# A gated cross-attention and block-quantized FFN on Trainium2: the DMAs that add proj's bias to x wait for the landing of the last transposing DMA of x

## The chip, the cores and the metric

The kernel runs on the 8 cores of one Trainium2 chip. Each core takes 4 of the 32 batches and the whole of the weights, and no core talks to another. The metric is the device time in microseconds of the slowest core, as the median over several executions.

## The reference

```python
# x, ctx (32, 256, 512); w_fc (2048, 512); w_proj (512, 2048)
def block_quant(v, m_bits=3, bk=32):      # along the last dim, in blocks of 32
    e = floor(log2(max(|v|) of the block))
    scale = exp2(e - m_bits)
    return round(v / scale) * scale

def lowprec_linear(x, w, b):
    return einsum('bsk,nk->bsn', block_quant(x), block_quant(w)) + b

h = gelu_tanh(einsum('eth,efh->etf', layernorm(x), ctx))
x = x + tanh(g_xattn) * einsum('etf,efh->eth', h, ctx)
h = gelu(lowprec_linear(layernorm(x), w_fc, b_fc))
x = x + tanh(g_ffn) * lowprec_linear(h, w_proj, b_proj)
```

## The kernel before

A core holds 1024 tokens (4 batches of 256) in 8 tiles of 128 tokens, and the tensor x in SBUF as [128, 8, 512] in f32. It is written with five hand-ordered streams of instructions, one to an engine, that are tied by semaphores. There is no scheduler: an engine executes its list in order, and a wait at its head holds up all that is behind it.

The first half (up to about 58 us) is the first residual. For each batch, x is normalized, transposed on PE and multiplied by ctx (`scores`, `mix`), with the gelu on ACT; in the gaps PE transposes and rounds w_fc into `fcT`. The second half is the FFN. For each batch b, POOL computes the second norm's scale and shift (`rstd_2`), ACT applies them (`norm2`, into `x2n`), DVE rounds the result in blocks (`x_max`, `x_steps`, `x_int`, `x_rounded`, into `xq`, bf16), and SP issues a transposing DMA (`turn_x(b)`, line 235) from `xq` into `xqT`, SBUF to SBUF. Its semaphore is `xqT_in[b]`. SP's list has turn_x(1), turn_x(0), turn_x(2), turn_x(3); the stores of the result follow.

PE then works in two groups g of 512 tokens (batches 0 and 1, batches 2 and 3). `fc(g, t)` (line 447) computes 128 hidden units in four matmuls; fc(1, 0) waits for `xqT_in[2]` and `xqT_in[3]`. ACT takes the gelu into `hid` and the magnitudes into `habs`, DVE finds the exponent of each block (`hidden_max`, `hidden_shift`) and rounds `hid` into `hq`, and `project` (line 481) multiplies by `projT`. Between fc(1, 1) and fc(1, 2) PE runs `block_sums` (line 456), 16 matmuls that give the sums of projT, which DVE copies into `wsum` (line 940).

Several additions are made by DMAs that accumulate in SBUF, issued by POOL (GpSimd) on its software queue, q0 in the profile: `add_proj` (w_proj onto the fill in `projT`, 4 DMAs), `add_bias(g)` (line 332, the gated bias of proj onto x, 4 tiles of 128 x 512 f32, or 1 MB, each), `add_hidden` (line 321, hid onto the fill in `hq`) and `add_result`. SP's loads and transposing DMAs are on q1. Behind add_proj(2), POOL's list is:

```python
            rstd_2(3)
            add_proj(3)
            add_bias(0)
            add_hidden(1)
            add_hidden(2)
            add_hidden(3)
            add_bias(1)
            add_result(0)
```

`add_bias` waits for `bias_ready` (the bias has been multiplied by the gate) and for `x2n_ready` = 8, since ACT's norm2 must have read x before the bias is added to it. `add_hidden` waits for `hq_filled`, which DVE gives. The bias has to be in x when the first result is added (`bias_in` = 32, in `add_result(0)` and in DVE's `residual2`), near the end.

Of the kernel before, what the change touches and what calls it, by code (L numbers as in the profile page):

```python
# [13 lines left out]
B, S, D = 32 // CORES, 256, 512  # L14
# [48 lines left out]
def gated_block(nc, x_dram, cols_dram, rows_dram, g_xattn, g_ffn, fc_dram, b_fc, proj_dram, b_proj, out_dram):  # L63
    place = {}

    with ExitStack() as stack:
# [11 lines left out]
        def sem(name):  # L78
            return stack.enter_context(nc.semaphore(name))
# [69 lines left out]
        xqT_in = [sem(f"xqT_in{b}") for b in range(B)]  # L149
# [134 lines left out]
        @block.gpsimd  # L284
        def _(pool):
            def rstd_1(n):

                at = slice(LN1[n][0], LN1[n][-1] + 1)
                pool.wait_ge(mv1_done, at.stop)
                nc.gpsimd.tensor_scalar(rstd1[:, at], mv1[:, at, 1], 1.0, EPS, ALU.mult, ALU.add).then_inc(eps1_done, 1)  # L290
                pool.wait_ge(eps1_done, n + 1)
                nc.gpsimd.tensor_tensor(rstd1[:, at], rstd1[:, at], power[:, :at.stop - at.start], ALU.pow).then_inc(rstd1_ready, 1)
                if at.start >= XN_VECTOR:
                    late = n - XN_VECTOR // MB
                    nc.gpsimd.tensor_scalar(shift1[:, at], mv1[:, at, 0], -1.0, 0.0, ALU.mult, ALU.add).then_inc(negated1, 1)
                    pool.wait_ge(negated1, late)
                    pool.wait_ge(rstd1_ready, n + 1)
                    nc.gpsimd.tensor_tensor(shift1[:, at], shift1[:, at], rstd1[:, at], ALU.mult).then_inc(stat1_ready, 1)

            def rstd_2(b):  # L300

                at = slice(MB * b, MB * (b + 1))
                pool.wait_ge(mv2_done, MB * (b + 1))
                nc.gpsimd.tensor_scalar(rstd2[:, at], mv2[:, at, 1], 1.0, EPS, ALU.mult, ALU.add).then_inc(eps2_done, 1)
                pool.wait_ge(eps2_done, b + 1)
                nc.gpsimd.tensor_tensor(rstd2[:, at], rstd2[:, at], power[:], ALU.pow).then_inc(rstd2_done, 1)
                nc.gpsimd.tensor_scalar(shift2[:, at], mv2[:, at, 0], -1.0, 0.0, ALU.mult, ALU.add).then_inc(negated2, 1)
                pool.wait_ge(rstd2_done, b + 1)
                pool.wait_ge(negated2, b + 1)
                nc.gpsimd.tensor_tensor(shift2[:, at], shift2[:, at], rstd2[:, at], ALU.mult).then_inc(stat2_ready, 1)  # L310

            def add_proj(c):

                pool.wait_ge(pfill_done, c // 2 + 1)
                pool.dma_start(projT[:, c], proj_raw[c], accum_op=ALU.add).then_inc(psum_in[c // 2], 16)

            def add_hidden(n):

                at = slice(*ROUNDS[0][n])
                pool.wait_ge(hq_filled, 1)  # L320
                pool.dma_start(hq[0][:, at, :], hid[0][:, at, :], accum_op=ALU.add).then_inc(hq_added[n], 16)

            def gate_bias():
                pool.wait_ge(proj_bias_in, 16)
                pool.wait_ge(gate_ready, 1)
                nc.gpsimd.tensor_scalar(proj_bias[:], proj_bias[:], gate[:, 1:2], 0.0, ALU.mult, ALU.add).then_inc(bias_ready, 1)

            def add_bias(g):

                pool.wait_ge(bias_ready, 1)  # L330
                pool.wait_ge(x2n_ready, MT)
                pool.dma_start(x[:, GT * g:GT * (g + 1), :], proj_bias[:].unsqueeze(1).broadcast_to([P, GT, D]),
                               accum_op=ALU.add).then_inc(bias_in, 16)

            def add_result(m):

                pool.wait_ge(y_scalar, m + 1)
                if m == 0:
                    pool.wait_ge(bias_in, 32)
                pool.dma_start(x[:, m, :], y[:, m, :], accum_op=ALU.add).then_inc(y_added[m], 16)  # L340

            nc.gpsimd.memset(eye[:], 0.0).then_inc(eye_zero, 1)
            pool.wait_ge(eye_zero, 1)
            nc.gpsimd.affine_select(out=eye[:], in_=eye[:], compare_op=ALU.not_equal, fill=1.0, base=0,
                                    pattern=[[-1, P]], channel_multiplier=1).then_inc(eye_ready, 1)
            nc.gpsimd.memset(power[:], -0.5).then_inc(power_ready, 1)
            pool.wait_ge(power_ready, 1)
            rstd_1(0)
            rstd_1(1)
            rstd_1(2)  # L350
            rstd_1(3)
            rstd_2(0)
            rstd_1(4)
            rstd_2(1)
            gate_bias()
            add_proj(0)
            rstd_2(2)
            add_proj(1)
            add_proj(2)
# [8 lines that stand above are left out]
            add_result(2)  # L368
            add_result(1)
            add_result(3)  # L370
# [765 lines left out]
```

## Time and profile before

| | us |
|---|---|
| median of 3 runs | 137.46 (137.04 to 138.02) |
| the profiled execution | 137.23 |
| its span, slowest core (core 3) | 135.4 |
| spans of the 8 cores | 132.6 to 135.4 |
| PE busy | 113.2 (84%) |
| DVE, ACT, POOL busy | 91.0, 80.3, 26.2 |

Span means first to last instruction of a core; the execution's own time is 1.83 us longer. All times in rows count from the span's start. PE is TensorE's matmuls, PEld its weight loads, DVE VectorE, ACT ScalarE, POOL GpSimd, SP SyncE; a "q" behind an engine is its queue of DMA issues. Releasers of a wait are inferred from semaphore events.

### The profile page before, as it was taken

The numbers are of one execution on the slowest core, as the hardware profiler recorded it, in microseconds if no ns is written. First come the engines' busy times: TensorE is split into PE (matmuls) and PEld (weight loads), VectorE is DVE, ScalarE is ACT, GpSimd is POOL, SyncE is SP. The second block draws the span as 40 slices with busy tenths as digits, with TensorE's granted clock in tenths as the row PEclk, the third lists the DMA queues.
The fourth block names the chain that finished last, engine by engine and source line by source line (L and its number), as shares of the span: only waits on it lengthen the run. The fifth ranks groups of instructions, "written<-read, shape, count | busy, mean of one in ns | idle before, by whom it ended". The sixth has DMA issues, their size and how long they took to land.

```text
span 135.4 us, 1743 instructions; the slowest of 8 cores (132.6 to 135.4 us)
## 1 busy us (share of the span) xinstructions
PE 113.2 (84%) x618; PEld 66.1 (49%) x618; DVE 91.0 (67%) x170; ACT 80.3 (59%) x108; POOL 26.2 (19%) x51
## 2 busy tenths in 40 slices
PE   0157769999999999999997602999999999999990
PEld 0147654785798776595432200344444444444430
DVE  1376282889889999889999990029940689990242
ACT  4025564677788698989899960628899911420000
POOL 2043300142050500360750000000370000360000
PEclk9999977999999999999999975799999999999998
DMA  3999999999999999299999996000099999299434
GB/s 108 225 309 212 380 305 371 307 369 306 356 308 148 302 332 206 43 120 136 129 127 126 184 164 103 0 0 5 0 129 134 139 158 193 38 175 253 191 119 184
DMA packets 11341, 25.03 MB, mean 185 GB/s; under 512 B 5060, under 2 KB 5060, under 8 KB 10436
## 3 DMA queue, kind: packets, MB, share of 16 engines
q1 hardware_dynamic: 8688, 18.10, 45.8%
q0 software_dynamic: 2640, 6.82, 34.6%
q8 instruction: 5, 0.08, 0.2%
q14 instruction: 4, 0.03, 0.1%
q10 hardware_dynamic: 4, 0.00, 0.0%
HBM read 14.95 MB, written 2.10 MB: 126 GB/s over the span
## 4 chain that ended last, share of the span: by engine, by line
PE 65%; DMA 17%; DVE 10%; issue 2%; SPq 1%; ACT 1%; DVEq 0%
PE ps_o L430 11%; PE ps_o L481 10%; DMA fc_raw<-w_fc_dram 9%; DMA xqT<-xq 8%; PE ps_h L414 8%; PE ps_h L447 6%; PE ps_t L481 5%; PE ps_t L447 5%; PE ps_h L481 5%; PE ps_t L394 4%; DVE xmax L851 3%; PE ps_o L456 3%; PE ps_t L396 2%; PE ps_t L395 2%; DVE pabs L909 2%
## 5 line engine op out<-in xcount | busy, mean ns | idle before, releaser
L447 PE MATMUL ps_h<-xqT,fcT 128*128 128x512 bf16 x64 | 16.6, 403 | 8.4 <-issue 7.2
L394 PE MATMUL ps_t<-eye,fc_raw 128*128 128x128 f32 x64 | 15.6, 284 | 1.9 <-issue 1.9
L430 PE MATMUL ps_o<-ctx,act 128*128 128x512 f32 x32 | 16.5, 642 | 0.0
L666 ACT ACTIVATE habs<-hid 128x1024 bf16<-128x1024 bf16 x16 | 16.3, 1066 | 0.0
L414 PE MATMUL ps_h<-norm,ctx 128*128 128x256 f32 (+1 forms) x80 | 16.2, 352 | 0.0
L447 PE MATMUL ps_t<-xqT,fcT 128*128 128x512 bf16 x64 | 15.3, 379 | 0.0
L481 PE MATMUL ps_o<-projT,hq 128*128 128x512 bf16 x64 | 14.8, 379 | 0.0
L447 PEld LDWEIGHTS ps_h<-xqT,fcT 128*128 128x128 bf16 x64 | 6.3, 103 | 17.3 <-issue 11.4
L656 ACT ACTIVATE hid<-ps_h,fc_bias 128x512 f32<-128x512 f32 x16 | 10.7, 692 | 6.4 <-PE ps_h L447 6.4
L396 PE MATMUL ps_t<-minus,fcmagic 128*128 128x128 bf16 x64 | 14.3, 224 | 0.0
L395 PE MATMUL ps_t<-eye,fcmagic 128*128 128x128 bf16 x64 | 14.3, 223 | 0.0
L414 PEld LDWEIGHTS ps_h<-norm,ctx 128*128 128x128 f32 x80 | 13.0, 202 | 1.1 <-ACT norm L630 0.2
L656 ACT ACTIVATE hid<-ps_t,fc_bias 128x512 f32<-128x512 f32 x16 | 10.8, 691 | 3.2 <-PE ps_t L447 3.2
L988 DVE TENSOR_TENSOR hq<-hid,hshift 128x1024 bf16<-128x1024 f32 (+2 forms) x9 | 11.5, 1340 | 0.0
L630 ACT CAST fcT<-ps_t 128x512 bf16<-128x512 f32 x16 | 9.1, 581 | 3.5 <-PE ps_t L396 3.5
L394 PEld LDWEIGHTS ps_t<-eye,fc_raw 128*128 128x128 f32 x64 | 9.2, 144 | 3.6 <-issue 3.3
L885 DVE TENSOR_TENSOR fcabs<-fcabs 128x512 bf16<-128x512 bf16 (+5 forms) x25 | 8.0, 321 | 3.7 <-ACT fcabs L673 3.0
L447 PEld LDWEIGHTS ps_t<-xqT,fcT 128*128 128x128 bf16 x64 | 6.3, 98 | 7.5
L481 PEld LDWEIGHTS ps_o<-projT,hq 128*128 128x128 bf16 x64 | 6.3, 98 | 7.5
L673 ACT ACTIVATE fcabs<-fc_raw 128x2048 bf16<-128x2048 bf16 (+1 forms) x5 | 7.8, 1570 | 3.1 <-DMA fc_raw<-w_fc_dram 3.1
L630 ACT COPY norm<-ps_t 128x512 f32<-128x512 f32 x8 | 4.5, 580 | 8.5 <-PE ps_t L385 8.5
L827 DVE SCALAR_TENSOR_TENSOR x<-ps_o,gate,x 128x512 f32<-128x512 f32 x8 | 6.0, 749 | 4.7 <-PE ps_o L430 4.6
(87 smaller groups left out, 185.2 us busy)
## 6 DMA issues: line engine op xcount, KB each, us to landing
fc_raw<-w_fc_dram SPq DMA_DIRECT2D x3, 1024.0 KB, 21.0
x<-x_dram SPq DMA_DIRECT2D x4, 512.0 KB, 7.9
ctx<-cols_dram SPq DMA_DIRECT2D x4, 512.0 KB, 19.1
ctx<-rows_dram SPq DMA_DIRECT2D x4, 512.0 KB, 19.8
proj_front<-w_proj_dram SPq DMA_DIRECT2D x2, 1024.0 KB, 26.5
proj_tail<-w_proj_dram SPq DMA_DIRECT2D x2, 1024.0 KB, 28.0
x<-proj_bias POOLq DMA_DIRECT2D x2, 1024.0 KB, 15.2
out_dram<-x SPq DMA_DIRECT2D x8, 256.0 KB, 2.1
```

What stands on the lines that cost most here:

```text
L394: pe.matmul(out, fc_raw[:, n, k * P:(k + 1) * P], eye[:], is_transpose=True, start=True, stop=False)
L395: pe.matmul(out, magic, eye16[:], start=False, stop=False)
L396: mm = pe.matmul(out, magic, minus16[:], start=False, stop=True)
L414: mm = pe.matmul(ps_h[:, b % RING, c * S + tokens.start:c * S + tokens.stop], cols[:, b, k, c * P:(c + 1) * P], xnT[:, b % RING, k, tokens ...
L430: mm = pe.matmul(ps_o[:, m % (RING * MB), :], act1[:, b, c, (m % MB) * P:(m % MB + 1) * P], rows[:, b, c, :], start=(c == 0), stop=(c == F ...
L447: mm = pe.matmul(hidden_bank(t), fcT[:, t, k, :], xqT[:, GT * g:GT * (g + 1), k, :], start=(k == 0), stop=(k == KT - 1))
L481: mm = pe.matmul(result_bank(GT * g + m), hq[g][:, t, m * P:(m + 1) * P], projT[:, :, t, :], start=(g == 0 and t == 0), stop=(last and t = ...
L630: nc.scalar.copy(dst, src).then_inc(copied, 1)
L656: nc.scalar.activation(hid[g][:, t, :], hidden_bank(t), ACT.Gelu, bias=fc_bias[:, t:t + 1]).then_inc(gelu_done, 1)
L666: nc.scalar.activation(habs[:, c % RING, 2 * k:2 * k + 2, :], upper(hid[g][:, t:t + 2, :]), ACT.Abs).then_inc(habs_ready, 1)
L885: nc.vector.tensor_tensor(fcabs[:, t:end, :half], fcabs[:, t:end, :half], fcabs[:, t:end, half:2 * half], ALU.max).then_inc(fcmax_done, 1)
L988: nc.vector.tensor_tensor(hq[g][:, at, :], hid[g][:, at, :], hshift[g][:].unsqueeze(1).broadcast_to([P, at.stop - at.start, TOK]), ALU.add ...
```

## The change

Each of the two DMAs that add the bias of proj to x gets one more wait: for `xqT_in[3]`, the landing of the last transposing DMA of x. The instructions and their order are the same on all engines.

```diff
             def add_bias(g):

                 pool.wait_ge(bias_ready, 1)
                 pool.wait_ge(x2n_ready, MT)
+                pool.wait_ge(xqT_in[B - 1], 16)
                 pool.dma_start(x[:, GT * g:GT * (g + 1), :], proj_bias[:].unsqueeze(1).broadcast_to([P, GT, D]),
                                accum_op=ALU.add).then_inc(bias_in, 16)
```

## Rows read from the trace of the kernel before

**Rows 1.** The page's first line.
```profile
span 135.4 us, 1743 instructions; the slowest of 8 cores (132.6 to 135.4 us)
```

**Rows 2.** Spans and mean granted TensorE clock of three of the cores.
```profile
core 0: 135.0 us, clock 0.957
core 1: 134.7 us, clock 0.961
...
core 3: 135.4 us, clock 0.958
```

**Rows 3.** Chain that ended last, 66 to 92 us: start, us, what.
```profile
71.42 11.50 DMA xqT<-xq
```

**Rows 4.** Timeline of PE, core 3: start, us, what, [idle before, releaser].
```profile
74.84 1.89 PE L447 MATMUL ps_t<-xqT,fcT 128*128 128x512 bf16 x8
83.97 3.18 PE L447 MATMUL ps_h<-xqT,fcT 128*128 128x512 bf16 x8 [7.24 <-issue]
```

**Rows 5.** Stretches of core 3: busy time by engine, PEclk, DMA share, GB/s.
```profile
76.70:79.70 3.00, 0.03 (x1) 0.00 (x0) 2.96 (x3) 3.00 (x4) 0.00 (x0) 1.00 1.12 195
79.80:84.00 4.20, 0.03 (x1) 0.06 (x2) 1.71 (x3) 0.20 (x1) 0.00 (x0) 0.50 0.94 127
```

**Rows 6.** The same of core 1, whose gap begins at 74.2 us.
```profile
74.20:76.30 2.10, 0.00 (x0) 0.00 (x0) 2.10 (x2) 2.10 (x3) 0.00 (x0) 1.00 1.10 192
76.40:81.40 5.00, 0.00 (x0) 0.00 (x1) 2.53 (x4) 1.05 (x2) 0.00 (x0) 0.50 0.98 139
```

**Rows 7.** The transposing DMAs; then us to landing of batch 0's and batch 3's.
```profile
L235 SPq DMA_TRANSPOSE xqT<-xq x4: 1613/2716/6170, 47.9 to 73.9; - x4
...
xqT<-xq SPq DMA_TRANSPOSE x1, 5.0
...
xqT<-xq SPq DMA_TRANSPOSE x1, 10.0
```

**Rows 8.** DMA queues (packets, MB, share): 76-80; q1 in 73.9-76, 80-83.5, 51.5-55, 53-54 us.
```profile
q0 software_dynamic: 331, 0.68, 97.4%
q1 hardware_dynamic: 320, 0.08, 16.1%
...
q1 hardware_dynamic: 2, 0.00, 0.2%
...
q1 hardware_dynamic: 1790, 0.44, 90.0%
...
q1 hardware_dynamic: 2114, 0.62, 107.6%
...
q1 hardware_dynamic: 1131, 0.25, 140.9%
```

**Rows 9.** Timeline of POOL, its DMA issues: start, us, what, [idle before, releaser].
```profile
67.46 0.91 POOL L315 DMA_DIRECT2D projT<-proj_tail  x1 [0.24 <-issue]
69.36 1.30 POOL L332 DMA_DIRECT2D x<-proj_bias  x1 [0.98 <-ACT x2n L644]
96.97 2.62 POOL L321 DMA_DIRECT2D hq<-hid  x3 [26.30 <-DVE hq L977]
```

**Rows 10.** Us to landing: last projT addition, bias 0, bias 1, first hidden addition.
```profile
projT<-proj_tail POOLq DMA_DIRECT2D x1, 512.0 KB, 7.7
...
x<-proj_bias POOLq DMA_DIRECT2D x1, 1024.0 KB, 12.7
...
x<-proj_bias POOLq DMA_DIRECT2D x1, 1024.0 KB, 17.8
...
hq<-hid POOLq DMA_DIRECT2D x1, 512.0 KB, 6.4
```

**Rows 11.** Timelines of ACT, DVE and PE, core 3, single rows.
```profile
78.95 1.05 ACT L666 ACTIVATE habs<-hid 128x1024 bf16<-128x1024 bf16 x1
...
80.85 0.69 DVE L955 TENSOR_TENSOR hmax<-hmax,habs 128x1024 bf16<-128x1024 bf16 x1
...
104.25 6.21 PE L481 MATMUL ps_o<-projT,hq 128*128 128x512 bf16 x28
```

## The prediction

> **What bounds the kernel now.** I read the span and the cores first, then the chain that ended last, then the timeline of PE, then the DMA queues. The span of the slowest core, core 3, is 135.4 us [rows 1], and core 0 is 0.4 us behind it [rows 2]. In the middle of the chain stands one piece that is no computation: 11.50 us of the transposing DMA of x [rows 3]. In PE's timeline the same place is an idle time of 7.24 us: a group of matmuls starts at 74.84 and ends at 76.73, and the next, fc(1, 0) and fc(1, 1), starts at 83.97 [rows 4]. From 83.97 to 132.0 PE has no idle time at all, so whatever is taken off this one gap comes off the end, as long as nothing else is late.
>
> fc(1, 0) waits for the last two transposing DMAs, those of batches 2 and 3. The one of batch 3 is issued at 73.9 and lands 10.0 us later, at 83.9, which is 0.07 us before PE starts [rows 7]. So it is this landing that ends the gap. The earlier pair (batches 1 and 0) shows another time for the same instruction: the one of batch 0, issued at 50.26, landed after 5.0 us [rows 7].
>
> The queues say what differs. From 76 to 80 us the packets of the software queue q0 (here the first bias DMA) take 97.4% of the 16 engines and those of the transposing DMAs on q1 take 16.1%; their counts are 331 and 320, one for one [rows 8]. A bias packet carries some 2 KB and a transposing one 256 bytes, so a queue served one packet in turn gets little of the time. From 80 to 83.5 us q0 has only its last packets, and q1 gets 1790 packets through. With the 2 before 76 us and the 320 beside the bias that makes 2112 for the pair. Around the first pair q1 had 2114 packets in 3.5 us, and 1131 of them from 53 to 54 us [rows 8], with no q0 beside it.
>
> The clock pays too. In the gap PE's granted clock is 1.00 up to 79.7 and 0.50 from 79.8 on [rows 5], which is 1.2 in place of 2.4 GHz, so the first eight matmuls behind the gap take 3.18 us, where the same eight took 1.89 before it [rows 4].
>
> **The change, part by part.** No instruction is added, removed or moved. Two waits are added on POOL's queue, one ahead of each bias DMA.
>
> The wait ahead of the first bias DMA. This DMA is issued at 69.36 now [rows 9], before either transposing DMA of the second pair, and lands after 12.7 us [rows 10]. It will be issued when batch 3 has landed. Then q0 carries nothing beside the transposing DMAs but the last addition to projT, which was issued at 67.46 and lands after 7.7 us, at 75.2 [rows 9, 10]. What does batch 3 then need? The trace doesn't show this pair without the bias, so it is bounded.
> - From the row nearest to it, batch 0 of the first pair: 5.0 us from issue to landing. That pair too came 2.3 us apart (47.9 and 50.26) and had large packets of loads beside its start. The second pair comes 2.5 us apart, with projT's addition beside its start. Landing: 73.9 + 5.0 = 78.9 us.
> - Upper bound: between 73.9 and 76 us q1 got only 2 packets through [rows 8], some 4.5 us after the first issue of the pair. If the start doesn't come sooner without the bias, the 2112 packets of the pair start at 75.9. At the pace of 1790 in 3.5 us they need 4.1. The last packets had gone by 83.5 us and the landing came at 83.9, so I allow 0.7 us from the one to the other: 80.7 us.
> - Lower bound: batch 3's own packets, half of the pair, at the best pace, 1131 in 1 us, behind the shortest issue, 1.6 us [rows 7], with batch 2 through by then: 73.9 + 1.6 + 0.9 + 0.7 = 77.1 us.
>
> I take 78.9, the row of the same instruction in the same position. PE then starts at 78.9 + 0.07 = 78.97, and the gap shrinks from 7.24 to 2.24 us: **5.0 us**.
>
> By the Trainium skill, page "DMA: Bandwidth & Descriptors", section "Latency and other measured facts", a transposing DMA moves an effective 261 GB/s; the queue rows show 0.44 MB in 3.5 us, about 126 GB/s, for nearly a pair. Were the page's figure reached, the estimate for the pair's 0.54 MB would be 2.1 us, the landing would come near the lower bound, and the time would be up to 1.8 us below my sum.
>
> The clock. The gap that is left, 76.73 to 78.97, is shorter than the 3.0 us for which core 3's clock stayed at 1.00 in the gap [rows 4, 5]. So the eight matmuls behind it should take 1.89 in place of 3.18: **1.29 us** more. On core 1 the clock had fallen 2.2 us into the gap [rows 6], so a gap of this length is at the edge there; but that core ends 0.7 us earlier than core 3 [rows 2], and it loses no more than it does now. Sum for core 3: 5.0 + 1.29 = 6.29 us.
>
> What is late next? Everything behind the gap hangs on PE, but ACT and DVE have work of their own to finish. ACT is done with the first group's magnitudes at 78.95 + 1.05 = 80.0 [rows 11], and the first gelu of the second group could come behind four matmuls, at 78.97 + 0.9 = 79.9. DVE ends its last step before wsum at 80.85 + 0.69 = 81.5 [rows 11], and the sums, 8 and 16 matmuls at the pace of 8 in 1.89 us, would be there at 78.97 + 5.7 = 84.6. ACT is 0.1 us late there and catches up while PE is at block_sums; so the whole stage moves by 6.29 us.
>
> What is queued behind the new wait on POOL? The three DMAs that add hid to hq, issued at 96.97 once DVE's fill lets them [rows 9]; by then moved to 96.97 - 6.29 = 90.7 us. The wait ends at 78.9, long before. But the bias DMA now runs ahead of them in the same queue. Before, it landed at 69.36 + 12.7 = 82.1, 6.9 us behind projT's last addition at 75.2, whose queue place it had to await. With a queue of its own: 78.9 + 1.3 (its issue) + 6.9 = 87.1 us, and even with the whole 12.7 us 91.6. The first figure is 3.6 us ahead of the hidden additions' issue and the second 0.9 behind it. Beyond that, PE needs the first hidden addition at 104.25 + 0.86 = 105.1 [rows 11], and it landed at 96.97 + 6.4 = 103.4 [rows 9, 10], which leaves 1.7 us. So a bias that lands up to 1.7 us behind their issue costs nothing, and I put this at nothing.
>
> One rule of the Trainium skill speaks against the new place of the DMA: "SBUF — State Buffer", section on the "DVE blocks DMA" trap, says that a DMA issued by GpSimd writes its descriptors through a port that DVE locks in its fast modes, and gives 620 ns that became 3100. DVE is at its bf16 maxima at 79 to 81.5 us. The estimate by it is 2.5 us more until the bias lands, 89.6 by the shorter figure, still ahead of the hidden additions; by the longer one 94.1, which is 3.4 behind their issue and would cost 1.7.
>
> The wait ahead of the second bias DMA asks for what has landed over 10 us before: nothing.
>
> **Sum.** Span 135.4 - 6.3 = 129.1 us. The profiled execution took 137.23 us, 1.83 outside of the span: 137.23 - 6.3 = 130.9. The median of the runs, 137.46, is 0.23 above it, so the forecast is 137.46 - 6.3 = **131.2 us**.
>
> **The rivals.**
> 1. *The transposing DMAs start no sooner.* Something other than the bias (projT's addition up to 75.2, or their own preparation) sets the 4.5 us to the first packets. Then the landing is near the upper bound, 80.7: a gap of 4.0 us, the clock falls as now, and the gain is 83.97 - 80.77 = 3.2 us: 134.3 us. For it: only 2 packets before 76, although the turn-taking with the bias should have let some through. Against it: the addition to projT is out of the way by 75.2.
> 2. *The transposing DMAs are slow by themselves* and the bias took only idle time: landing at 83.9 as now, 137.4 us. For it: even with q0 nearly silent, the 1790 packets took 3.5 us. Against it: the 5.0 us of batch 0, and the 16.1% beside 97.4%.
> 3. *The bias DMA holds up the hidden additions; slower.* This needs the second case, so that the bias is issued at 83.9, and a bias that takes the 17.8 us which the second one took [rows 10], for instance because its descriptors wait: landing at 101.7, which is 4.7 us behind the hidden additions' issue at 96.97. Of these 1.7 are slack, and PE loses 3.0 us in group 0: 140.5 us. It decides from the point where the bias lands more than 1.7 us behind that issue. Against it: those 17.8 us had 1.5 MB of hidden additions ahead in the queue.
>
> **How the numbers follow.** Chances: 0.62 for the forecast, 0.25 for the first rival, 0.09 for the second, 0.04 for the third. About 1% (1.4 us) is what a measurement of this kernel tells from no change. The forecast and the first rival are faster by more than that: 0.87. The second is no change: 0.09; the third slower: 0.04. The range: the lower bound, landing at 77.1, gives 1.8 us more than the forecast, 129.4; the upper end is the first rival with 0.3 us for the runs' spread, 134.6. What is left out is the second and third rivals, 0.13, and a little below.
>
> **What would show it.** Right: the bias DMA issued at about 79 us, no packets of q0 between 75 and 80, batch 3 landing about 5 us after its issue, PE's gap near 2.2 us, the eight matmuls behind it near 1.9 us at clock 1.00, and POOL's wait for the fill still ended by DVE. The first rival would show q1's first packets at 75.9 again; the second a landing 10 us after issue with q0 silent; the third PE idle ahead of the projections of group 0, released by a hidden addition. A gap that closes while the clock still falls would make the gain 5.0 and the time 132.5.

## The result and the profile after

The changed kernel takes 129.09 us (median, 127.68 to 129.48) where the kernel before took 137.69 beside it: a ratio of 0.936, 95% interval 0.928 to 0.945. On another chip, in the experiments below, it gave 0.940 (0.933 to 0.946). Times are medians of all runs; runs in which the cores of a die show a lower clock and take longer stand in the medians but not in the ratios. The forecast of 131.2 us had the direction and the mechanism, but the time lies 0.3 us below the lower end of its range, 129.4: two terms of its sum, the landing of batch 3 and the price of the clock, were too small.

The granted clock and the share of the DMA engines in 40 slices, in the kernel before and, behind the first line of its page, in the changed one:

```profile
PEclk9999977999999999999999975799999999999998
DMA  3999999999999999299999996000099999299434
...
span 127.0 us, 1743 instructions; the slowest of 8 cores (124.6 to 127.0 us)
...
PEclk9999976999999999999999999999999999999999
DMA  4899999999999999809999990970799998499524
```

Core 3 is the slowest again, so its rows can be laid beside those of before. The dip of slices 24 to 26 is gone; the one of slices 6 and 7 is in both, and in the changed kernel only core 3 has it. PE's timeline at the same place:

```profile
74.00 1.89 PE L448 MATMUL ps_t<-xqT,fcT 128*128 128x512 bf16 x8
76.78 1.89 PE L448 MATMUL ps_h<-xqT,fcT 128*128 128x512 bf16 x8 [0.89 <-issue]
78.51 3.62 PE L457 MATMUL ps_o<-projT,minus 128*128 128x512 bf16 x16
```

The gap of 7.24 us [rows 4] is 0.89 us, and the eight matmuls behind it take 1.89 in place of 3.18. The transposing DMAs, and the time to landing of batch 3's (answers to [rows 7]):

```profile
L235 SPq DMA_TRANSPOSE xqT<-xq x4: 1379/1913/3111, 47.0 to 73.1; - x4
...
xqT<-xq SPq DMA_TRANSPOSE x1, 3.6
```

Batch 3 lands 3.6 us after its issue at 73.1, not 10.0. The queues from 72 to 73 and from 72 to 76 us (packets, MB, share; [rows 8]):

```profile
q0 software_dynamic: 32, 0.13, 134.6%
...
q1 hardware_dynamic: 2002, 0.50, 76.5%
q0 software_dynamic: 49, 0.14, 35.0%
```

Between 72 and 76 us nearly the whole pair goes through, 2002 packets, beside the last 49 on q0; in the first of these microseconds, 72 to 73, there are packets of q0 alone. POOL's timeline ([rows 9]), and the bias's time to landing ([rows 10]):

```profile
66.62 0.91 POOL L315 DMA_DIRECT2D projT<-proj_tail  x1 [0.24 <-issue]
77.28 1.30 POOL L333 DMA_DIRECT2D x<-proj_bias  x1 [9.74 <-DMA xqT<-xq]
88.48 2.62 POOL L321 DMA_DIRECT2D hq<-hid  x3 [9.91 <-DVE hq L978]
...
x<-proj_bias POOLq DMA_DIRECT2D x1, 1024.0 KB, 7.9
```

The new wait holds POOL for 9.74 us. The bias then lands at 77.28 + 7.9 = 85.2, 3.3 us ahead of the hidden additions' issue, which is still released by DVE's fill. So the wait costs nothing behind it.

The core's 8.4 us (135.4 to 127.0) divide at PE's gap. The gap begins at 75.89 in place of 76.73 (0.84 us, in the half that the change doesn't touch), it is 6.35 us shorter, and from fc(1, 0)'s start to the end of the span (the stage, below) it takes 50.2 us in place of 51.4 (1.2). Across the eight cores the third part is larger: before, that stage took 51.4 to 53.6 us, 52.4 on average, and after it takes 50.2 to 50.3 on every core. The gap goes from 6.9 to 7.4 us (7.1 on average) to 0.8 to 1.3 (0.9). The two averages give 6.2 + 2.2 = 8.4 us.

### The profile page after: what moved, and what is told of

Read it like the earlier page. It is cut to its first block, busy times and chain, and to the rows that moved or that the text cites. A ratio compares the mean times of both kernels' runs of the same rounds, so it can differ in the third digit from the quotient of the medians.

```text
span 127.0 us, 1743 instructions; the slowest of 8 cores (124.6 to 127.0 us)
## 1 busy us (share of the span) xinstructions
PE 112.0 (88%) x618; PEld 65.9 (52%) x618; DVE 90.9 (72%) x170; ACT 80.4 (63%) x108; POOL 25.2 (20%) x51
## 4 chain that ended last, share of the span: by engine, by line
PE 71%; DMA 9%; DVE 6%; ACT 5%; issue 4%; POOL 2%; SPq 1%; DVEq 0%; POOLq 0%
PE ps_o L431 12%; PE ps_o L482 11%; DMA fc_raw<-w_fc_dram 9%; PE ps_h L415 8%; PE ps_h L448 7%; PE ps_t L448 7%; PE ps_t L482 5%; PE ps_h L482 5%; PE ps_t L395 5%; PE ps_o L457 3%; PE ps_t L397 2%; PE ps_t L396 2%; DVE pabs L910 2%; ACT hid L657 2%; PE ps_t L386 2%
## 5 line engine op out<-in xcount | busy, mean ns | idle before, releaser
L448 PE MATMUL ps_h<-xqT,fcT 128*128 128x512 bf16 x64 | 15.3, 379 | 2.0 <-ACT hid L657 1.1
```

The lines of the kernel that those rows point to most:

```text
L448: mm = pe.matmul(hidden_bank(t), fcT[:, t, k, :], xqT[:, GT * g:GT * (g + 1), k, :], start=(k == 0), stop=(k == KT - 1))
```

## The experiments

Ratios are to the kernel before on the same chip; the changed kernel's own is 0.936 and 0.940. It wasn't run on the chip of the first four experiments.

**The bias behind the hidden additions, without the wait.**

```diff
             add_proj(3)
-            add_bias(0)
             add_hidden(1)
             add_hidden(2)
             add_hidden(3)
+            add_bias(0)
             add_bias(1)
```

> The kernel before without the new wait; the first bias DMA is issued behind the three hidden additions instead. Theory (only the overlap of the first bias DMA with the transposing pair matters): batch 3 lands 3.6 us after issue, PE's gap is 0.9 us, and the time is that of the changed kernel, a ratio of 0.93 to 0.945. Rival (part of the gain comes from where the bias DMA now runs, 79 to 85 us, ahead of the hidden additions): ratio above 0.95.

Measured: 131.51 us, ratio 0.961 (0.955 to 0.968). In the middle it is the changed kernel: core 6, the slowest, has batch 3 landing after 3.5 us and a gap of 0.81. But the time is above the changed kernel, by 2.4 us between the medians and by 2.9 to 3.4 by the ratios. The ratio is on the rival's side, above 0.95, but its reason was only half right: it isn't the early start of the bias DMA that gains, it is its place at the queue's end that costs. POOL's timeline of this kernel:

```profile
88.07 3.63 POOL L332 DMA_DIRECT2D x<-proj_bias  x2
113.32 3.52 POOL L340 DMA_DIRECT2D x<-y  x4 [21.62 <-DMA x<-proj_bias]
```

The two bias DMAs now stand in the queue behind 1.5 MB of hidden additions, and the additions of the result wait for them: they are issued 38.6 us after fc(1, 0)'s start at 74.75, where in the changed kernel it is 108.44 - 76.78 = 31.7. From fc(1, 0) to the end it takes 55.0 us in place of 50.2 (53.1 to 55.0 on the eight cores), though PE's last matmul ends 46.8 us behind fc(1, 0)'s start in both kernels. So the gain comes from taking the bias off the pair, and the place it is moved to decides whether all of it is kept: the quiet stretch from 77 to 88 us costs nothing, the queue's end does.

**Half of the bias early.**

```diff
-            def add_bias(g):
+            def add_bias(t, end):
                 ...
+                if t > 0:
+                    pool.wait_ge(xqT_in[B - 1], 16)
+                pool.dma_start(x[:, t:end, :], ...)
                 ...
-            add_bias(0)
+            add_bias(0, 2)
+            add_bias(2, 4)
             ...
-            add_bias(1)
+            add_bias(4, 8)
```

Left out are the two waits for `bias_in`, which go from 32 to 48.

> The first bias DMA is cut in two: tiles 0 and 1 at the old place with no wait, tiles 2 and 3 behind batch 3's landing. Theory (all of q0's bytes issued ahead are worked off before the pair ends, some 6.4 us for 1 MB): batch 3 lands about 3.2 us later than in the changed kernel, near 6.8 us after issue, gap about 4 us, the clock falls on most cores, ratio 0.96 to 0.975. Rival (the mere presence of a bias DMA at the pair's start, not its length, costs the 6.4 us): landing near 10 us, ratio 0.99 to 1.00.

Measured: 134.46 us, ratio 0.982 (0.975 to 0.989). Batch 3 lands after 6.6 to 7.1 us on the eight cores, as the theory had it, and the gap is 3.9 to 4.4. The time to landing of batch 3 on the slowest core and PE's timeline there:

```profile
xqT<-xq SPq DMA_TRANSPOSE x1, 7.0
```

```profile
74.73 1.89 PE L450 MATMUL ps_t<-xqT,fcT 128*128 128x512 bf16 x8
80.95 3.32 PE L450 MATMUL ps_h<-xqT,fcT 128*128 128x512 bf16 x8 [4.32 <-issue]
```

The ratio is above the expected 0.96 to 0.975, which did not follow from the expected gap: 2.9 us less of 137.4 is 0.979. Half of the bias gives back 2.9 us of gap, but none of the clock: the eight matmuls still take 3.32 us, and the stage takes 51.7 to 53.1 us, 52.4 on average, as in the kernel before. The clock's price is not in proportion to the gap: it is whole at 4.3 us and absent at 0.9.

**Both bias DMAs early.**

```diff
             add_bias(0)
+            add_bias(1)
             add_hidden(1)
             add_hidden(2)
             add_hidden(3)
-            add_bias(1)
```

> The kernel before with both bias DMAs at the old place of the first. Theory: 2 MB ahead of and beside the pair, all worked off before the pair ends: batch 3 lands some 16 us after issue, PE's gap is 13 to 14 us; at the end the stage behind hidden additions is no shorter, ratio 1.04 to 1.05. Rival (the pair takes its turns and gets done beside the second bias DMA, since a turn is shared one for one): landing at 13 us or less, ratio 1.02 or less.

Measured: 142.73 us, ratio 1.040 (1.035 to 1.046). Batch 3 lands after 15.1 to 15.9 us and the gap is 12.6 to 13.4. On the slowest core:

```profile
xqT<-xq SPq DMA_TRANSPOSE x1, 15.9
```

With the other runs this is close to a straight line: 3.6 us with none of the bias ahead, 7.0 with half a MB, 10.0 with one, 15.5 with two, or about 6 us for each MB. That is what q0 needs for it (0.68 MB in 4 us, [rows 8]). Taking turns gives the transposing DMAs no protection: the pair has four times as many packets as 1 MB of bias (2112 against some 510 of 2 KB) and twice as many as 2 MB, so all of q0's are through before its own are.

**PE kept busy in the gap.**

```diff
+            def keep_busy(count):
+                pe.wait_ge(x2_ready, MT)
+                for n in range(count):
+                    pe.matmul(ps_o[:, 0, :], minus16[:], ..., start=True, stop=True)
                 ...
             fc(0, 15)
+            keep_busy(32)
             fc(1, 0)
```

> The kernel before with 32 matmuls of no use (6.9 us at the full clock) ahead of fc(1, 0), into a bank that is free then; nothing else is changed. Theory: batch 3 still lands 10 us after issue, but the clock stays at 1.00, and the stage behind fc(1, 0)'s start takes 50.2 us on each core in place of 51.4 to 53.6: 1.3 us less on the core least touched and 3.4 on the most touched; ratio 0.98 to 0.99. Rival (the stage is longer for another reason than the clock, such as bias traffic): the stage stays above 51.4 us, ratio 0.995 to 1.01.

Measured: 134.83 us, ratio 0.984 (0.979 to 0.989). PE's timeline on the slowest core, and the stretches on either side of fc(1, 0)'s start (the granted clock is the third column from the end):

```profile
75.51 7.07 PE L454 MATMUL ps_o<-fcT,minus 128*128 128x512 bf16 x32
82.87 1.89 PE L447 MATMUL ps_h<-xqT,fcT 128*128 128x512 bf16 x8 [0.29 <-issue]
84.59 3.62 PE L461 MATMUL ps_o<-projT,minus 128*128 128x512 bf16 x16
```

```profile
75.50:82.80 7.30, 7.08 (x33) 3.04 (x31) 4.92 (x6) 3.44 (x5) 0.00 (x0) 1.00 1.04 158
82.80:90.00 7.20, 7.13 (x34) 3.27 (x35) 1.72 (x3) 3.87 (x6) 0.00 (x0) 1.00 0.01 2
```

Batch 3 still lands after 9.9 us, but from fc(1, 0) to the end it takes 133.0 - 82.87 = 50.1 us, as in the changed kernel (50.1 to 50.5 on the eight cores). So the clock alone is worth 0.016 x 137.4 = 2.2 us (1.5 to 2.9 by the interval), with the transposing DMAs left as slow as they were.

**The changed kernel again, with x_rounded(2) ahead of x_max(3), and with the last addition to projT behind the pair.** The three ran on one chip.

> The changed kernel again, on the chip of the next two: a ratio of 0.93 to 0.945, and in the profile a gap of 0.8 to 1.3 us on every core and a stage of 50.2 us behind it.

Measured: 129.0 us, ratio 0.940 (0.933 to 0.946). Gap 0.77 to 1.20 us, stage 50.1 to 50.4.

```diff
-            x_max(3)
             x_rounded(2)
+            x_max(3)
```

> The changed kernel with DVE's x_rounded(2) ahead of x_max(3), so that batch 2's transposing DMA is issued some 1.8 us earlier and batch 3's at the same time. Theory A (the packets of the pair can't start beside q0's last addition to projT, which runs until 72.9): q1's first packets stay where q0 falls silent, batch 3's landing and the time are those of the changed kernel within 0.5%. Theory B (the pair starts a fixed 2.4 us after its issue): first packets 1.8 us earlier, batch 2 out of the way, gap 0.0 to 0.4 us, 0.5 to 0.9 us less than the changed kernel.

Measured: 128.38 us, ratio 0.939 (0.934 to 0.944), not to be told from the changed kernel. Batch 2's DMA is issued 1.8 us earlier, but q1's first packets come 4.3 to 4.4 us after the issue where they came after 2.5 to 2.9; the gap is 0.85 to 1.22 us. They come as q0 falls silent, and theory B is refuted. Theory A isn't shown by it: in the kernel before they came 4.5 us after the issue too, and there q0 was not silent but full of the bias's packets [rows 8]. What holds up the pair's start stays open.

```diff
             rstd_2(3)
+            pool.wait_ge(xqT_in[B - 1], 16)
             add_proj(3)
             add_bias(0)
```

Left out here are the moves on DVE and PE, which the expectation names.

> The changed kernel with the last addition to projT behind the landing of batch 3 as well; proj_rounded(1) moves behind hidden_max(0, 2) on DVE, weight_sums behind round_hidden(0, 0), and block_sums behind fc(1, 5) on PE. Nothing of q0 is then beside the pair but the end of the third addition. Theory A: q1's first packets come under 2 us after batch 2's issue, batch 3 lands 3.0 to 3.6 us after its own, gap 0 to 0.9 us, and the time is up to 0.9 us below the changed kernel, unless DVE's moved 2.3 us hold up the hidden additions (then 0 to 1 us above). Theory B (the pair's own preparation sets the start): first packets still 2.4 us after issue, gap 0.8 us.

Measured: 133.24 us, ratio 0.970 (0.963 to 0.977). The pair behaves as theory A says: first packets 1.1 us after issue, batch 3 landing after 3.0 to 3.1 us, gap 0.31 to 0.37. The time is worse by 4.2 us, much more than was expected. Batch 3's landing, PE's and DVE's timelines, and two stretches with the granted clock in the third column from the end, all of core 5:

```profile
xqT<-xq SPq DMA_TRANSPOSE x1, 3.1
```

```profile
81.92 1.04 PE L449 MATMUL ps_h<-xqT,fcT 128*128 128x512 bf16 x4 [0.49 <-ACT hid L658]
85.62 5.31 PE L458 MATMUL ps_o<-projT,minus 128*128 128x512 bf16 x16 [2.66 <-DVE projT L937]
```

```profile
83.27 2.29 DVE L937 TENSOR_TENSOR projT<-projT,pshift 128x4096 bf16<-128x4096 bf16 x1 [2.06 <-DMA projT<-proj_tail]
```

```profile
85.62:87.20 1.58, 1.58 (x6) 0.65 (x7) 1.51 (x3) 0.00 (x0) 0.00 (x0) 0.80 1.12 193
87.30:89.90 2.60, 2.60 (x8) 0.92 (x7) 2.40 (x7) 0.00 (x0) 0.00 (x0) 0.50 0.32 54
```

DVE waits 2.06 us for projT's addition, and PE 2.66 us for DVE. The addition to projT is needed some 8 us behind the pair, where the bias isn't needed for 30. The eight cores take the loss apart. All have this wait of PE, 2.45 to 2.66 us. On three of them the clock stays at 1.00, block_sums takes 3.63 us and the span is 128.2 to 128.4. On the other five the clock falls behind the wait and block_sums takes 5.31; four of these have spans of 129.6 to 129.8, and core 5, which also has the early dip, 132.3. So the fall costs 1.7 us. On core 0, without it, the stage takes 53.7 us, 3.5 more than in the changed kernel; 2.5 of these are the wait and 0.5 the idle time before it.

**The first pair behind all loads.**

```diff
+            load_fc_bias()
+            for c in range(NC):
+                sp.wait_ge(proj_in[c], 16)
+            for b in range(B):
+                sp.wait_ge(rows_in[b], 16)
             turn_x(1)
-            load_fc_bias()
             turn_x(0)
```

> The changed kernel with SP waiting, ahead of the first pair of transposing DMAs (batches 1 and 0), until all loads of ctx and w_proj have landed; the load of fc's bias goes ahead. Theory (batch 0's 5.0 us, which the forecast took for batch 3, held the end of the loads, that share queue q1 with it): batch 0 lands 3.1 to 3.6 us after its issue, and the time is that of the changed kernel within 1%. Rival (the first pair is slower by itself): batch 0 still lands after 5.0 us or more.

Measured: 140.31 us, ratio 1.020 (1.013 to 1.027). The experiment moved its object: the pair now fell beside the first two additions to projT. The queues of core 4 from 58 to 60 and from 60 to 62 us:

```profile
q0 software_dynamic: 64, 0.26, 114.3%
q1 hardware_dynamic: 63, 0.02, 6.3%
...
q1 hardware_dynamic: 1425, 0.36, 93.9%
q0 software_dynamic: 16, 0.00, 0.4%
```

64 packets against 63: the same taking of turns, with another accumulating DMA and another pair, and a transposing DMA of this pair takes up to 14.4 us to land. PE waits 4.0 to 11.1 us for this pair ahead of group 0, which is where the time goes. Where the queues were quiet a transposing DMA took 3.0 to 3.1 us, for batch 1 on core 2 as for batches 2 and 3. So a DMA of the first pair isn't slower by itself, which speaks against the rival, though batch 0 landed late here too, after 8.5 to 14.4 us beside the additions. That its 5.0 us in the kernel before came from the loads beside it fits, but batch 0 itself was never seen beside nothing.

## Why the prediction missed

Two terms of the sum were too small. The landing of batch 3 was put at 5.0 us and took 3.6: 1.35 us of time. The clock was put at 1.29 us, the price on core 3, and was worth 2.2 for the kernel: 0.9 us. Together they are nearly all of the 2.3 us between the gain of 6.3 that was forecast and the 8.6 between the medians.

*What bounds the kernel.* Right: the gap was ended by batch 3's landing, and nothing else came late behind it: the stage takes 50.2 us, as short as with PE kept busy (50.1).

*The landing of batch 3.* This is the larger of the two terms that were mis-sized. The forecast took 5.0 us from batch 0 and got 78.9 us; measured were 3.6 us (3.5 to 4.0 on the eight cores). The row came from a DMA with large packets of loads on its own queue. The last addition to projT was a shorter disturbance than those; that this is the whole difference isn't shown. The bound from below (3.2 us) and the one from above (6.8) held. Of the 4.5 us to q1's first packets, 2.0 went with the bias on core 3, and the experiment without the addition to projT took another 1.4: rival 1 had a true part, but a small one. The pair's pace of 126 GB/s, beside which the prediction put the 261 of the Trainium skill ("DMA: Bandwidth & Descriptors", "Latency and other measured facts"), was likewise that of a disturbed pair in part, yet a DMA that landed alone in 3.0 us moved only 0.26 MB in that time, some 87 GB/s.

*The clock.* That a short gap keeps the clock up was right, and on core 3 the size too (1.29 us forecast, 1.2 found). But the time is that of the slowest core, and core 3 had lost least. The others lost up to 3.4 us between fc(1, 0) and the end, and the run with PE kept busy gives 2.2 for the kernel's time. The forecast looked at core 1's clock and set it aside because core 1 ended earlier. But core 3 was the slowest by what lies ahead of the gap: its gap begins at 76.7 us, behind an early dip of the clock, against 73.5 to 75.8 on the others. And in the runs that are compared the slowest core is another one from run to run. So 6.35 + 2.2 = 8.5 us, against 6.3 forecast and 8.2 to 8.8 measured. The range went wrong by the same: its lower end added a faster landing to core 3's price of the clock, and no cores' spread at all. One premise was luckier than it looks. The forecast held that a gap of 2.24 us would leave the clock at 1.00; behind waits of 2.45 to 2.66 us, in the experiment with the last addition to projT behind the pair, it fell on five cores of eight. The gap of 0.9 us never put that to the test.

*The wait's cost on POOL.* Right: nothing, with 3.3 us of cover where 3.6 was reckoned on a later gap. The trap that the prediction weighed, from the Trainium skill ("SBUF — State Buffer", the "DVE blocks DMA" trap), does not show here: POOL's issue takes 1.30 us as before and the bias lands after 7.9. But it was not put to the test either. By the Trainium skill's section the trap belongs to a 2-port mode of DVE, which an fp32 copy from SBUF to SBUF triggers. During the issue, 77.28 to 78.58, DVE ran only bf16 TENSOR_TENSOR, and no row shows that those, or the maxima of the prediction, run in such a mode.

*The rivals.* The second (slow by themselves) is refuted: 3.5 to 4.0 us in the changed kernel, 3.0 to 3.1 on quiet queues. The third (the hidden additions held up) didn't come, but its kind did: the first experiment shows that a bias too far back in q0 costs 2.9 to 4.8 us at the end, by core.

## What to carry to other kernels

A DMA whose landing engines wait for should be looked at beside every other queue's packets: two queues take turns packet by packet (331 against 320 here), and the one with many small packets (here 256 bytes) comes last, behind all bytes of the other, if the other has fewer packets. A transfer that isn't needed for long belongs in a stretch that is quiet and ahead of the next use of its queue; neither as early as its inputs allow nor at the list's end. And where the gap of an engine closes, price its clock on all cores, not on the slowest of one profile.

## What was not expected of the hardware

A transposing DMA of 256 KB, SBUF to SBUF, makes 1056 packets and landed in 3.0 to 3.1 us on a quiet queue; an accumulating DMA beside it added about 6 us for each MB (5.5 to 6.8), up to 2 MB. Its first packets came 1.1 us after the issue with q0 silent. With q0 at work on the last addition to projT they came as it ended, 2.5 to 2.9 us after the issue and 4.3 to 4.4 where the issue was 1.8 us earlier; with a bias DMA queued behind it they came 4.4 to 4.6 us after, and with two 5.2 to 5.4, beside the bias's packets. The 4 KB packets don't shut q1 out, since the last experiment has 64 of them beside 63 of q1; the mechanism of the late start isn't shown.

TensorE's granted clock stayed at 1.00 (2.4 GHz) through gaps of 0.8 to 1.3 us and fell to 0.50 (1.2 GHz) in, or just behind, gaps of 3.9 us and more. Behind waits of 2.45 to 2.66 us it fell on five cores and stayed on three. Once fallen it stayed down after PE had resumed, for 2.6 us on core 3 and 5.1 on core 1 of the kernel before, so a gap of nearly the same length cost the cores between 1.2 and 3.4 us. The stretches before and behind the rise, of core 3 and of core 1:

```profile
84.00:86.50 2.50, 2.50 (x7) 0.83 (x8) 0.00 (x0) 0.63 (x2) 0.00 (x0) 0.50 0.00 0
86.60:90.00 3.40, 3.40 (x17) 1.50 (x16) 0.00 (x0) 2.42 (x3) 0.00 (x0) 1.00 0.00 0
...
81.50:86.50 5.00, 5.00 (x12) 1.65 (x13) 0.00 (x0) 3.10 (x4) 0.00 (x0) 0.50 0.00 0
86.60:90.00 3.40, 3.40 (x18) 1.51 (x17) 0.67 (x2) 0.07 (x1) 0.00 (x0) 1.00 0.00 0
```
